# First weights split in two operations, splines ahead of the base, and the last output block's terms through PSUM

### What does this kernel compute?

```python
x_flat = x.reshape(b, c, h * w).transpose(0, 2, 1)
base = silu(x_flat) @ W_base.T + b_base
spline = sigmoid(x_flat[..., None] * bases)            # 3 bases
h = concat([base + spline.reshape(b, L, -1) @ W_spline.T + b_spline, txt], axis=1)
n = layernorm(h)
h = h + n + attention(rmsnorm(n) * g_pre, w_qkv, ...)
x = layernorm(h)
lstm_out = lstm(x)                                     # T steps, width 256
g = argmax(lstm_out @ W_lin.T + b_lin)                 # 0 or 1
w = g * lstm_out
inc = cumsum(w, axis=1)
ffn = 2.0 * lstm_out + (inc - w) * fw_att + (inc[:, -1:] - inc) * bw_att
return h + x + ffn
```

### Which lines change?

Four things. (1) The spline weights are split in two VectorE operations each instead of three, all three before the first image parts; `wqkv` likewise without the float32 step; `wba` is scaled on ScalarE after its splines instead of on GpSimd ahead of its own. (2) In the first chunk alone TensorE starts with the spline products, high parts first, and ends with the base; the bias sum goes ahead of the first `turned_rows`. (3) The text and `g_pre` are loaded ahead of `w_base`, and `w_qkv` behind it; ScalarE computes one `Tanh` on a constant as soon as that is set; TensorE runs 16 matmuls whose result is not used before its first product. (4) At the end the last block's 2h and its inc term with the total go from ScalarE to PSUM, so VectorE does two operations for it instead of three; 18 unused matmuls stand between the logits and the first transposes.

```diff
--- before.py
+++ after.py
@@ -122,6 +122,7 @@
         root_expo = sb("root_expo", [P, WIDE])
         hh_bias = sb("hh_bias", [1, 8 * P])
         first_sig = sb("first_sig", [P, 1])
+        first_tanh = sb("first_tanh", [P, 1])
 
         mem_e = sb("mem_e", [P, MEM])
         mem_eT = sb("mem_eT", [MEM, P])
@@ -317,6 +318,10 @@
         def copied(n):
             return (eT_act if COPIES[n] == "s" else eT_dve), COPIES[:n + 1].count(COPIES[n])
 
+        def load_text(eng, c):
+            eng.dma_start(rows[:, tiles(c), :], txt[chunk(c - CI), :].rearrange("(t p) d -> p t d", p=P))\
+                .then_inc(txt_in[c - CI], 16)
+
         block = ctx.enter_context(nc.Block())
 
         @block.sync
@@ -331,19 +336,14 @@
             load_x(0)
             for j in SPLINES:
                 sp.dma_start(wsp32[:, j], w_spline[:, j]).then_inc(wsp_in[j], 16)
+            sp.dma_start(gpre[:], g_pre).then_inc(wqkv_in, 16)
+            load_text(sp, CI)
             sp.dma_start(wba[:], w_base).then_inc(wba_in, 16)
-
-            def load_text(c):
-                sp.dma_start(rows[:, tiles(c), :], txt[chunk(c - CI), :].rearrange("(t p) d -> p t d", p=P))\
-                    .then_inc(txt_in[c - CI], 16)
-
-            for dst, src in ((gpre[:], g_pre), (wqkv32, w_qkv)):
-                sp.dma_start(dst, src).then_inc(wqkv_in, 16)
-            load_text(CI)
+            sp.dma_start(wqkv32, w_qkv).then_inc(wqkv_in, 16)
             for dst, src in ((bias_rows[0:1, 0, :], b_spline), (bias_rows[0:1, 1, :], b_base)):
                 sp.dma_start(dst, src).then_inc(bias_rows_in, 16)
             load_x(1)
-            load_text(CI + 1)
+            load_text(sp, CI + 1)
             load_x(2)
             sp.dma_start(staged[:, 1], w_ih).then_inc(lstm_in, 16)
 
@@ -351,7 +351,7 @@
                 .then_inc(lstm_in, 16)
             sp.dma_start(hh_bias[:], b_hh).then_inc(lstm_in, 16)
 
-            sp.wait_ge(wqkv_ready, 1)
+            sp.wait_ge(wqkv_ready, HALVES)
             sp.dma_start(gate_bias, b_ih).then_inc(lstm_in, 16)
             load_x(3)
             sp.dma_start(staged[:, 0], w_hh).then_inc(whh_in, 16)
@@ -421,9 +421,6 @@
                             .then_inc(low_pool, 1)
 
             pool.wait_ge(consts, 8 + HEADS)
-            pool.wait_ge(wba_in, 16)
-            pool.tensor_scalar(wba[:], wba[:], 0.5 * W_SCALE, None, ALU.mult).then_inc(wba_ready, 1)
-            pool.wait_ge(wba_ready, 1)
             splines_low(0)
             split = 0
             def norm_powers(c):
@@ -514,13 +511,16 @@
                     if n == 0 and c >= 0:
                         rows_high(c)
 
+            act.wait_ge(consts, 3)
+            act.activation(first_tanh[:], ones[:, 0:1], ACT.Tanh)
             act.wait_ge(hbase_ready, 1)
             splines(0, -1)
+            act.wait_ge(wba_in, 16)
+            act.activation(wba[:], wba[:], ACT.Copy, scale=0.5 * W_SCALE).then_inc(wba_ready, 1)
             act.wait_ge(gpre_ready, 1)
+            act.wait_ge(wqkv_in, 2 * 16)
             for h in range(HALVES):
-                act.activation(wqkv32[:, h, :], wqkv32[:, h, :], ACT.Copy, scale=gpre[:, h:h + 1]).then_inc(wqkv_step, 1)
-            act.wait_ge(wqkv_step, HALVES)
-            act.activation(wqkv[:, 0], wqkv32, ACT.Copy).then_inc(wqkv_step, 1)
+                act.activation(wqkv[:, 0, h, :], wqkv32[:, h, :], ACT.Copy, scale=gpre[:, h:h + 1]).then_inc(wqkv_step, 1)
             def keys(c):
                 act.wait_ge(k_psum, c + 1)
                 act.activation(kT_all[:, chunk(ORDER[c])], p_k[:, 0:CH], ACT.Copy, scale=1.0 / W_SCALE).then_inc(k_kept, 1)
@@ -639,26 +639,44 @@
             def tokens(k, t):
 
                 out, tok = p_tok[k % 2][:, chunk(t, E)], chunk(t, P)
-                if t == 0:
+                if t == 0 and k > 0:
                     pe.wait_ge(silu_ready, k + 1)
-                for h in range(HALVES):
-                    pe.matmul(out, slu[k % 2][:, h, tok], wba[:, h, :], start=(h == 0), stop=False)
-                products = [(j, h, wp, sp) for j in SPLINES[:1] for wp, sp in PARTS for h in range(HALVES)]
-                products += [(j, h, wp, sp) for wp, sp in PARTS for j in SPLINES[1:] for h in range(HALVES)]
+
+                def base():
+                    for h in range(HALVES):
+                        mm = pe.matmul(out, slu[k % 2][:, h, tok], wba[:, h, :], start=(h == 0 and k > 0),
+                                       stop=(h == HALVES - 1 and k == 0))
+                    return mm
+
+                if k > 0:
+                    base()
+                if k == 0:
+                    products = [(j, h, wp, sp) for j in SPLINES for wp, sp in PARTS[:2] for h in range(HALVES)]
+                    products += [(j, h, *PARTS[2]) for j in SPLINES for h in range(HALVES)]
+                else:
+                    products = [(j, h, wp, sp) for j in SPLINES[:1] for wp, sp in PARTS for h in range(HALVES)]
+                    products += [(j, h, wp, sp) for wp, sp in PARTS for j in SPLINES[1:] for h in range(HALVES)]
                 for j, h, wp, sp in products:
-                    if t == 0 and (j, h, wp, sp) == (SPLINES[0], 0, *PARTS[0]):
-                        if k == 0:
-                            pe.wait_ge(wsp_ready, 1)
-                        pe.wait_ge(spl_low, k + 1)
-                    if t == 0 and k == 0 and (j, h, wp, sp) == (SPLINES[1], 0, *PARTS[0]):
-                        pe.wait_ge(wsp_ready, NB)
-                    if t == 0 and h == 0 and j != SPLINES[0]:
+                    n = SPLINES.index(j)
+                    if t == 0 and h == 0 and k == 0:
                         if (wp, sp) == PARTS[0]:
-                            pe.wait_ge(spline_ready, k * NB + SPLINES.index(j) + 1)
+                            pe.wait_ge(wsp_ready, n + 1)
+                            pe.wait_ge(spline_ready, n + 1)
                         elif (wp, sp) == PARTS[2]:
-                            pe.wait_ge(low_pool, k * POOL_NB + SPLINES.index(j))
-                    mm = pe.matmul(out, spl_parts[k % 2][:, sp, j, h, tok], wsp[:, wp, j, h, :], start=False,
-                                   stop=((j, h, wp, sp) == products[-1]))
+                            pe.wait_ge(*((spl_low, 1) if n == 0 else (low_pool, n)))
+                    elif t == 0 and h == 0:
+                        if (wp, sp) == PARTS[0]:
+                            pe.wait_ge(*((spl_low, k + 1) if n == 0 else (spline_ready, k * NB + n + 1)))
+                        elif (wp, sp) == PARTS[2] and n > 0:
+                            pe.wait_ge(low_pool, k * POOL_NB + n)
+                    mm = pe.matmul(out, spl_parts[k % 2][:, sp, j, h, tok], wsp[:, wp, j, h, :],
+                                   start=(k == 0 and (j, h, wp, sp) == products[0]),
+                                   stop=(k > 0 and (j, h, wp, sp) == products[-1]))
+                if k == 0:
+                    if t == 0:
+                        pe.wait_ge(silu_ready, 1)
+                        pe.wait_ge(wba_ready, 1)
+                    mm = base()
                 return mm
 
             def turned_queries(c):
@@ -680,7 +698,7 @@
             def keys_queries_values(c):
                 pe.wait_ge(uT_ready, c + 1)
                 if c == 0:
-                    pe.wait_ge(wqkv_ready, 1)
+                    pe.wait_ge(wqkv_ready, HALVES)
 
                 reach(pe, k_kept, c)
                 for h in range(HALVES):
@@ -724,15 +742,16 @@
                 for _ in range(n):
                     pe.matmul(into[:], ones16[:], wsp[:, 0, 0].rearrange("p h e -> p (h e)"), start=True, stop=True)
 
+            for _ in range(16):
+                pe.matmul(p_v[:], ones16[:], ones16[:].unsqueeze(1).broadcast_to([P, 4, P]), start=True, stop=True)
+
             for i in range(C - 1):
                 k = i - 1
                 if 0 <= k < CI:
 
                     reach(pe, h_taken, k - 1)
-                    if k == 0:
-                        pe.wait_ge(wba_ready, 1)
                     tokens(k, 0)
-                if i >= 1:
+                if i >= 1 and k != 0:
                     turned_rows(i - 1)
                 if k == 0:
 
@@ -745,6 +764,7 @@
                     for r in range(2):
                         mm = pe.matmul(p_c[:, 0:E], w_row[:], bias_rows[0:1, r, :], start=False, stop=(r == 1))
                     mm.then_inc(bias_psum, 1)
+                    turned_rows(i - 1)
                 if 0 <= k < CI:
                     tokens(k, 1).then_inc(tok_psum, 1)
                 if i >= 1:
@@ -849,14 +869,11 @@
             def spline_weights(n):
 
                 j = SPLINES[n]
-                flat = "p h e -> p (h e)"
                 dve.wait_ge(wsp_in[j], 16)
-                dve.tensor_scalar(wsp32[:, j].rearrange(flat), wsp32[:, j].rearrange(flat), 0.5 * W_SCALE, None, ALU.mult)\
-                    .then_inc(wsp_step, 1)
-                dve.wait_ge(wsp_step, 2 * n + 1)
```

(39 more changed lines are left out.)

### What does the profiler show before the change?

How to read it: one execution, slowest core, us unless ns; L and a number is a source line. 1 busy time by engine, 2 the same in 40 slices (tenths; PEclk the granted TensorE clock), 3 DMA queues, 4 the chain that set the end, 5 groups by cost and what they waited for, 6 DMA issues and landing times.

```text
span 635.1 us, 23120 instructions; the slowest of 8 cores (631.2 to 635.1 us)
## 1 busy us (share of the span) xinstructions
PE 599.5 (94%) x9525; PEld 558.0 (88%) x9525; DVE 481.5 (76%) x1533; ACT 376.0 (59%) x1211; POOL 266.6 (42%) x430
## 2 busy tenths in 40 slices
PE   2999999999999899999999999999999999999964
PEld 1798888888878779999999999999999999999533
DVE  5689998888669977677767777767777767777896
ACT  4787888886459964555445544445444445444482
POOL 3579888887835422322222222222222222222291
PEclk9999999999999999999999999999999999999996
DMA  6611011100000000000000000000000000000005
GB/s 166 202 49 35 22 32 34 34 19 1 2 1 2 2 2 3 4 3 3 4 2 4 3 3 4 2 4 2 4 3 2 4 3 4 2 3 4 2 0 152
DMA packets 12396, 13.08 MB, mean 21 GB/s; under 512 B 1656, under 2 KB 11262, under 8 KB 12032
## 3 DMA queue, kind: packets, MB, share of 16 engines
q1 hardware_dynamic: 11232, 11.04, 6.2%
q10 hardware_dynamic: 1056, 0.52, 0.3%
HBM read 9.20 MB, written 2.36 MB: 18 GB/s over the span
## 4 chain that ended last, share of the span: by engine, by line
PE 57%; DVE 4%; issue 1%; ACT 0%; DVEq 0%
PE bank L1395 29%; PE bank L71 28%; DVE w L1546 1%; DVE sums L1574 1%; PE bank L1429 1%; DVE inc L1551 1%; DVE cpair L1492 0%; DVE cpair L1487 0%; DVE inc L1555 0%; ACT gi L1286 0%; DVE hop L1501 0%; DVE sums L1577 0%; DVE hop L1497 0%; DVEq L1589 0%; ACT tc L1294 0%
## 5 line engine op out<-in xcount | busy, mean ns | idle before, releaser
L1395 PE MATMUL bank<-hop,whh 128*128 128x72 f16 x5712 | 205.7, 198 | 1.0 <-DVE hop L1497 0.9
L1395 PEld LDWEIGHTS bank<-hop,whh 128*128 128x128 f16 x5712 | 200.6, 100 | 2.7 <-DVE hop L1497 2.1
L71 PE MATMUL bank<-xr_words,wih 128*128 128x216 f16 (+3 forms) x2016 | 200.8, 252 | 1.8 <-issue 1.0
L71 PEld LDWEIGHTS bank<-xr_words,wih 128*128 128x128 f16 x2016 | 174.8, 97 | 2.5 <-issue 2.4
L1286 ACT ACTIVATE gi<-bank 128x144 f32<-128x144 f32 x240 | 56.7, 288 | 150.4 <-PE bank L1395 149.3
L1487 DVE SCALAR_TENSOR_TENSOR cpair<-gi 128x72 f32<-128x72 f32 x240 | 50.0, 235 | 89.8 <-ACT gi L1286 89.8
L1168 POOL TENSOR_TENSOR hid<-fo,tc 128x72 f32<-128x72 f32 x128 | 48.4, 399 | 149.1 <-ACT tc L1294 149.1
L1492 DVE TENSOR_TENSOR_SCAN cpair<-fo,cpair 128x144 f32<-128x144 f32 x240 | 97.2, 447 | 0.0
L1168 POOL TENSOR_TENSOR warm_h<-fo,tc 128x72 f32<-128x72 f32 x112 | 41.4, 386 | 127.1 <-ACT tc L1294 127.1
L1294 ACT ACTIVATE tc<-cpair 128x72 f32<-128x72 f32 x240 | 64.4, 268 | 30.9 <-DVE cpair L1492 20.9
L1289 ACT ACTIVATE fo<-bank 128x144 f32<-128x144 f32 x240 | 73.4, 306 | 5.7
(11 more groups left out here) (170 smaller groups left out, 753.0 us busy)
## 6 DMA issues: line engine op xcount, KB each, us to landing
xc<-x SPq DMA_DIRECT2D x16, 256.0 KB, 2.8
out<-inc SPq DMA_DIRECT2D x7, 256.0 KB, 3.8
xr_words<-w_ih SPq DMA_DIRECT2D x1, 1024.0 KB
xr_words<-w_hh SPq DMA_DIRECT2D x1, 1024.0 KB, 7.1
wun_both<-w_spline SPq DMA_DIRECT2D x3, 256.0 KB, 5.4
rows<-txt SPq DMA_DIRECT2D x2, 256.0 KB, 7.5
ekT_both<-w_ih SPq DMA_DIRECT2D x1, 512.0 KB
out<-inc ACTq DMA_DIRECT2D x2, 256.0 KB, 4.4
```

The source lines that it names most:

```text
L71: return pe.matmul(gate_view(bank)[:, g, :, segs], wih[:, wp, kc, half * 4 + pair * 2 + g, :], xr[:, xp, kc, l0:l0 + GROUP, k0 + segs.star ...
L1395: last = pe.matmul(gates(s, half, m // 2)[:, m % 2, k, :], whh[:, part[0], kc, half * 4 + m, :], hop[:, par, part[1], kc, :], start=False, ...
```

### How long did it take before?

| | |
|---|---|
| time, median of 3 runs | 638.02 us (637.83 to 638.81) |
| profiled execution | 637.45 us |
| its span, slowest core / all cores | 635.1 us / 631.2 to 635.1 us |
| PE busy | 599.5 us (94%) |
| DVE, ACT, POOL busy | 481.5, 376.0, 266.6 us |

### What happened to the run time?

The kernel now needs 0.99% less time.

The kernel after takes 632.33 us (median), beside 638.21 us for the kernel before on the same chip: a ratio of 0.9901, 95% interval 0.9882 to 0.992, so 6.3 us faster (5.1 to 7.5) of the 638.02 us at the head of this document. The profiled execution took 632.33 us, with spans of 626.7 to 630.2 us; its slowest core is core 7, that of before was core 3.

What follows compares the result with a forecast made beforehand. TensorE was taken to set the time, full in all but the first and last two slices; 638.0 less 5.6 us (start) and 3.8 us (end) gave 628.6, taken as 629.0 us, range 626.5 to 632.5.

Steps and rivals of the forecast that it cites:

- the sum: Whole kernel: 638.0 less 5.6 at the start and 3.8 at the end, 628.6 us, taken as 629.0.
- TensorE full from the keys on: After the keys start: TensorE is full, so nearly all of the 5.6 us gained at the start reaches the end.
- The end, 3.8 us: Last block: VectorE's first operation no longer stands until GpSimd's run ends; first store near 620.0 instead of 623.99 us.
- The start, 5.6 us: Before TensorE is full: earlier spline products and text rows let keys start near 19.8 instead of 25.53 us.
- The strongest way to slower: Start and end: half-clock unused matmuls hold TensorE, later w_qkv delays keys beyond 25.5 us: 640 us; slower: 0.02.

### Why was the prediction right, and where not?

The forecast was 629.0 us (626.5 to 632.5), 5.6 us from the start and 3.8 from the end; measured were 632.33 us, 6.3 less than before by the ratio. That is inside the range only near its upper end: the start was worth less than half of what the sum had for it, and the width of the range took that in. The main cause of the gain is that VectorE no longer stands behind GpSimd at the end: with the end's changes alone the kernel took 634.47 us, a ratio of 0.9947 or 3.4 us; with the start's alone the ratio was 0.9961, 2.5 us.

*TensorE full from the keys on, so that the start's gain reaches the end: right.* From the first keys' matmul to the total of the running sum it was 591.6 us before and 591.9 after, on the slowest cores. (The page of before was read as nine tenths or more in all slices but the first and the last two; the fourteenth has eight, which changes nothing here.)

*The end, 3.8 us: right, in size and in cause.* It was said that VectorE's first operation for the last block stood (4.65 us) until GpSimd's additions ended, and would not with one operand in PSUM. It takes 0.73 us now, and with that operand alone put back in SBUF it took 4.67 or 4.68 us on three cores and 2.3 us of the gain were lost (about 2 either way). The Trainium skill, page "SBUF — State Buffer", section "Terms", describes a pair of SBUF ports for which VectorE and GpSimd arbitrate, held for a whole instruction, with the loser fully blocked; the trace agrees, 4.68 us through four GpSimd operations on one core and 0.98 on another where VectorE came first, GpSimd then taking 1.72 instead of 1.28. The first store moved from 6.85 to 3.14 us behind the total, and the end with it, since the stores fill the DMA engines for some 8 us either way: from the first store to the end of the span it was 11.1 us before and 11.3 after on the slowest cores. What was not seen is that only four of the eight cores of that execution had the long wait; the others had 4.9 us to the first store, but the slowest core counts. The unused matmuls there show no worth: without them the ratio was 0.9898, with them 0.9901.

*The start, 5.6 us: the term that was mis-sized.* It was worth 1.6 us on the slowest core of the traces and 2.5 in the time with the start's changes alone. The sum had the base products done near 13 us, the text rows ready at 15.3 and the keys at 19.8. Even the five cores that kept their clock had the base done at 14.7 to 15.3 us and the keys at 20.4 to 20.9; the slowest core had them at 17.3 and 23.94. Three things failed in it.

First, VectorE's operations were priced as if alone. Beside GpSimd's low parts two of them took 1.64 and 1.63 us on the slowest core instead of 0.69, and the text rows were ready at 16.7 us (median), not 15.3. With these low parts on VectorE, GpSimd idle, they were ready at 15.7, and the keys at 18.9 to 19.7 on all cores against 20.4 to 20.9 on the cores of the kernel after that kept their clock: 1.2 to 1.5 us. The same mechanism had been read rightly from the end's rows, and was not asked of the start.

Second, TensorE's clock was taken to stay. It ran 16 unused matmuls, then bursts of 0.6 us and more with waits of about 1.0 us and more, and on three of eight cores the granted clock fell to 0.50; the bias sum took 1.63 to 2.54 us there instead of 1.47, and the keys came at 22.0, 22.2 and 23.9 us. As the slowest core sets the time, this is paid in full. With the waits filled by unused matmuls no core fell, all eight had their keys by 20.9 us, and the cores that kept their clock afterwards ended by 627.8 to 628.4 us, in five executions, instead of 629.4 to 630.2.

Third, the 5.6 us were counted from the one profiled core, whose keys at 25.53 us were the latest of eight (median 23.77). A start at 19.8 us is 4.0 us under the median.

With both costs away, by the low parts on VectorE, the cores not held back later ended by 626.6 to 627.7 us in four executions, 1.7 to 3.6 under the kernel after. The forecast had 2.7 us too much (9.0 less against 6.3), which is of that size. That time cannot be had so: both kernels that kept TensorE at full clock through the start were then granted 0.81 of it on some pairs of cores, from about 22 us to about 180, and took 654.92 and 653.57 us. The strongest way to slower that was named, later loads and unused matmuls at half clock, did not come: the first product began at 8.9 us, and nothing on the slowest core waited for a load after VectorE's first spline weights at 7.49 us.

### What carries over to other kernels?

Where VectorE and GpSimd work side by side, price a VectorE operation with two SBUF operands by its rows beside GpSimd, and put one operand in PSUM where the end hangs on it. With eight cores read all eight before you take a gap for a gain: the slowest core before and after need not be the same, and a cost that falls on some cores is paid whole. When TensorE is started earlier, look at the granted clock afterwards, as the gain can be taken back by a later fall, and time the kernel many times: a fall that costs 20 us and comes in one execution of three, as it did over the four kernels with this start, outweighs on average a gain of 6.

### What did the runs show of the hardware that was not expected?

A granted clock of 0.81. It came in every execution, nine in all, of the two kernels whose start had no fall to 0.50 in the profile, on two to six of the eight cores, always in pairs (cores 2 to 5 in one profile, 0, 1, 6 and 7 in the other), and lasted about 158 us; it cost some 25 us of span. It is not theirs alone: with 2h put back in SBUF, where cores 4 and 5 fell to 0.50 in the start, the profile has it on cores 2, 3, 6 and 7. The Trainium skill, page "TensorE: Matmul & The Clock Gate", section "Seeing it yourself", tells of a peak-current limiter that takes a whole die to 13/16 of the clock once three of its cores run dense matmuls; 13/16 is the 0.81 of these rows. Of 23 executions of the four other kernels with the new start (the kernel after; that kernel with 2h back in SBUF, or without the unused matmuls of the end; the kernel before with the start's changes) eight took 656 to 690 us with cores at a mean clock of 0.95 or lower, one of them an execution of the kernel after; of these only the one profiled shows that it is the 0.81. So it is the new start that brings it on, by what part of it was not tried; that it is eight cores starting their dense work close together, at full clock, is only a guess.

The fall to 0.50 in the start went with how early the unused matmuls were done. In the profiles of those four kernels 14 of 32 cores fell, and all 14 had finished their 16 unused matmuls by 8.6 us; none of the 14 cores that finished them later fell, and four finished as early and kept the clock. No run tried this by itself.

The record of the clock and the matmuls disagree at the very start of the kernel before: 1.00 is granted from 0 to 20 us on its core 3, while 12 spline matmuls of 256 columns take 2.74 us there and 18 such take 2.13 us once TensorE has been busy. Before the first rise the durations have to be read, not the column.

GpSimd can hold VectorE off for longer than one operation: 4.68 us, through four of them in a row, although VectorE's was waiting at each change from one to the next. In the same execution five cores of eight had it done in 1.00 us or less. How many cores stand so long changes from one execution to the next: four in the profile of the kernel before, six with the start's changes alone.
